# Reordering the head of a recommender kernel, and moving layer 3 within its steady loop

## The chip, the cores and the metric

The kernel runs on one core of one Trainium2 chip. The metric is the device time of one execution in microseconds (us). Three runs of the kernel before took 58.49, 58.65 and 59.15 us; their median, 58.65 us, is the time before.

## The reference

For 2,048 pairs of a user and an item, the kernel fetches one row of 256 floats from each of two tables and scores the pair. The core of the reference is:

```
ue = user_emb[user];  ie = item_emb[item]
x0 = concatenate([ue, ie])                  # 2048 x 512
x1 = x0 * (x0 @ cw1)[:, None] + x0
x2 = x0 * (x1 @ cw2)[:, None] + x1
h  = relu(x0 @ dW1 + db1)                   # 512 -> 256
h  = relu(h @ dW2 + db2)                    # 256 -> 128
h  = relu(h @ dW3 + db3)                    # 128 -> 64
out = concatenate([x2, h]) @ Wo + bo        # one score per pair
```

All of it is in 32-bit floats.

## The kernel before, in words

**Tiling.** The 2,048 rows are 16 tiles of 128, and two tiles make a pair, p = 0 to 7 (`LAST` is 7). Tiles 0 and 1 are the early tiles (`EARLY` is 2); they have functions of their own that treat the user half and the item half of a tile apart (`table` 0 and 1, two chunks of 128 columns each). Every engine has one instruction stream, written out by hand, and the streams meet only at semaphores. So an instruction runs after all that stands before it on its engine and after its semaphores.

**One tile's way.** GpSimd (POOL) issues two indirect DMAs that gather the user and item rows into `x` (L181, for t from 1; the first user gather is L170). They are issued one behind another. From tile 2 on they also wait until ScalarE (ACT) has prefilled that tile of `x` with the table's last row (`fill`, L208). TensorE (PE) transposes the tile by four matmuls against the identity (`transpose_tile`, L438; for early tiles `transpose_early`, L426). ACT copies the result from PSUM into `xT_hi`, rounded to a shorter float (`hi_of`, L212; `early_hi_of`, L216). VectorE (DVE) subtracts, which gives the remainder `xT_lo` (`lo_of`, L289; `early_lo_of`, L295). Layer 1 is then three products for each of four chunks: hi by hi and hi by lo weights in `layer1_hi` (L463 and L464, eight matmuls of 260 columns for a tile), and lo by hi weights in `layer1_lo` (L469, four matmuls). In all of them the transposed tile is the stationary operand, so the first weight load of `layer1_hi` waits for ACT's copy. For early tiles the same lines are L449, L450 and L455. Four more columns of the weights give the products with `cw1`, `cw2` and `Wo`.

ACT keeps the result as `h1` (`keep_h1`, L221); PE transposes that into `hT_bank` (`transpose_h1`, L480, two transposes a tile). DVE splits it per pair with the bias in it (`split_h1`, L334 and L338). PE does layer 2 for the pair (`layer2`, L491, L492, L495), ACT applies bias and relu (`keep_h2`, L229), and PE does layer 3 (`layer3`, L506, two products that the trace shows as four instructions). DVE adds b3 and forms the score's deep part (`add_b3`, `deep_scores`). The last pair has shorter functions of its own (L517, L530, L537). Its second half gets b3 from a product of a row of ones with the bias, in PSUM (`spread_b3_last`, L521, one row deep and 64 columns), before layer 3 is added on top.

**The steady loop on PE.** Iteration p, from 2 to 7, issues: `transpose_h1(2p-2)`, `layer3(p-2)`, half of `layer1_hi(2p)`, `transpose_h1(2p-1)`, the other half, `transpose_tile(2p+1)`, `layer1_lo(2p)`, `layer2(p-1)`, `layer1_hi(2p+1)`, `transpose_tile(2p+2)`, `layer1_lo(2p+1)`. So between the transposes of an even tile and `layer1_hi` of that tile stand the lo product of the tile before, two transposes of `h1`, and layer 3.

**The head.** PE keeps itself busy with products of ones (`keep_warm`, L541) until the first gathers have landed. Besides the early tiles it must do some small things once: turn the biases b1 and b2 into columns (`biases_to_columns`, L408), spread b3, the deep part of `Wo` and `bo` over all partitions (`spread_tail_row`, L399, one row deep), and multiply b1 into layer 2 (`fold_b1`, L415). The item half of tile 0 waits for a merge on DVE (L314). The trace of before shows L408 and L399 at 10.5 us and L415 at 13.9 us. The layer 2 weights are issued on SP's queue (L155) once the first early transpose is done.

Of the kernel before, what the change touches and what calls it, by code (L numbers as in the profile page):

```python
# [14 lines left out]
def recommender(nc, user_ids, item_ids, user_emb, item_emb, cw1, cw2,  # L15
                dW1, db1, dW2, db2, dW3, db3, Wo, bo, scores):
    f32, f32r, i32 = mybir.dt.float32, mybir.dt.float32r, mybir.dt.int32
    ALU, ACT = mybir.AluOpType, mybir.ActivationFunctionType
# [11 lines left out]
    C2 = H1 // P  # L30
    TABLES = (user_emb, item_emb)
    LAST = PAIRS - 1
# [8 lines left out]
    with ExitStack() as ctx:  # L41
# [154 lines left out]
        @block.scalar  # L196
        def _(act):
            last = item_emb.shape[0] - 1
            act.dma_start(ids[:, 1, :], item_ids.rearrange("(p t) -> p t", t=TILES)).then_inc(ids_landed[1], 16)
            act.wait_ge(end_row_zeroed, 1)  # L200
            act.dma_start(end_row[0:1, 1, :], item_emb[last:last + 1, :]).then_inc(end_row_landed[1], 16)
            act.dma_start(w1[:, 0:CH, :], dW1[0:HALF, :].rearrange("(c p) n -> p c n", p=P)).then_inc(w1_landed[0], 16)
            act.dma_start(w1[:, CH:C1, :], dW1[HALF:D, :].rearrange("(c p) n -> p c n", p=P)).then_inc(w1_landed[1], 16)
            act.preload_act_table(ACT.Relu)

            def fill(t):
                if t < TILES:
                    nc.scalar.activation(x[:, t, :, :], end_rows[:, :, :], ACT.Copy).then_inc(filled, 1)  # L208

            def hi_of(t):  # L210
                act.wait_ge(xT_done, t - EARLY + 1)
                nc.scalar.activation(xT_hi[:, t, :, :], tp[t % 2][:, :], ACT.Copy).then_inc(hi_ready, 1)  # L212

            def early_hi_of(t, table):
                act.wait_ge(early_T_done, 2 * t + table + 1)
                nc.scalar.activation(xT_hi[:, t, table * CH:(table + 1) * CH, :], early_bank[2 * t + table][:, 0:HALF],  # L216
                                     ACT.Copy).then_inc(early_hi_ready, 1)

            def keep_h1(t):
                act.wait_ge(h1_done, t + 1)  # L220
                nc.scalar.activation(h1[:, t, :], h1p[t % 2][:, 0:W], ACT.Copy).then_inc(h1_kept, 1)  # L221

            def keep_h2(p):
                act.wait_ge(h2_done, p + 1)
                if p == 0:
                    act.wait_ge(b2_ready, 1)
                if p >= 2:
                    act.wait_ge(h3_done, p - 1)
                nc.scalar.activation(h2[:, p % 2, :], h2p, ACT.Relu, bias=b2_folded[:, 0:1]).then_inc(h2_ready, 1)  # L229

            for table in range(2):
                act.wait_ge(end_spread, table + 1)
                nc.scalar.activation(end_rows[:, table, :], endp[table], ACT.Copy).then_inc(end_kept, 1)
                act.wait_ge(end_kept, table + 1)
                nc.scalar.activation(x[:, 1, table, :], end_rows[:, table, :], ACT.Copy).then_inc(x1_filled, 1)
            act.wait_ge(w1_landed[1], 16)
            nc.scalar.activation(w1_hi[:, CH:C1, 0:H1], w1[:, CH:C1, :], ACT.Copy).then_inc(w1_item_hi_ready, 1)
            fill(2)
            early_hi_of(0, 0)
            early_hi_of(0, 1)  # L240
            fill(3)
            early_hi_of(1, 0)
            keep_h1(0)
            early_hi_of(1, 1)
            fill(4)
            act.wait_ge(w2_landed, 16)
            nc.scalar.activation(w2_hi[:, :, :], w2[:, :, :], ACT.Copy).then_inc(w2_hi_ready, 1)
            fill(5)
            for p in range(1, PAIRS):
                hi_of(2 * p)  # L250
                keep_h1(2 * p - 1)
                fill(2 * p + 4)
                hi_of(2 * p + 1)
                keep_h1(2 * p)
                fill(2 * p + 5)
                keep_h2(p - 1)
            act.wait_ge(h1_done, TILES)
            for cols in (slice(0, P), slice(P, W)):
                nc.scalar.activation(h1[:, TILES - 1, cols], h1p[(TILES - 1) % 2][:, cols], ACT.Copy).then_inc(h1_last_kept, 1)  # L259
            for s in range(S):  # L260
                act.wait_ge(h2_last_done, s + 1)
                act.wait_ge(h3_done, LAST - 1)
                nc.scalar.activation(h2[:, LAST % 2, s * P:(s + 1) * P], h2_last[s], ACT.Relu,
                                     bias=b2_folded[:, 0:1]).then_inc(h2_last_ready, 1)

        @block.vector
        def _(dve):
# [24 lines left out]
            def early_lo_of(t, table):  # L292
                dve.wait_ge(early_hi_ready, 2 * t + table + 1)
                chunks = slice(table * CH, (table + 1) * CH)
                nc.vector.tensor_tensor(xT_lo[:, t, chunks, :], early_bank[2 * t + table][:, 0:HALF].rearrange("p (c n) -> p c n", c=CH),  # L295
                                        xT_hi[:, t, chunks, :].bitcast(f32), ALU.subtract).then_inc(early_lo_ready, 1)
# [17 lines left out]
            nc.vector.scalar_tensor_tensor(x[:, 0, 1, :], end_rows[:, 1, :], at_end[:, 0:1], x[:, 0, 1, :],  # L314
                                           ALU.mult, ALU.add).then_inc(merged, 1)
            early_lo_of(0, 0)
            early_lo_of(0, 1)
            early_lo_of(1, 0)
            dve.wait_ge(biasT_done, 1)
            nc.vector.tensor_copy(bias[:, :], biasp).then_inc(bias_ready, 1)  # L320
            dve.wait_ge(tail_spread, 1)
            nc.vector.tensor_copy(tail_rows[:, :], tailp).then_inc(tail_kept, 1)
            dve.wait_ge(bias_ready, 1)
            nc.vector.tensor_scalar(neg_b1[:, :], bias[:, 0:C2], -1.0, None, ALU.mult).then_inc(neg_b1_ready, 1)
            early_lo_of(1, 1)
            dve.wait_ge(w2_hi_ready, 1)
            nc.vector.tensor_tensor(w2_lo[:, :, :], w2[:, :, :], w2_hi[:, :, :].bitcast(f32), ALU.subtract).then_inc(w2_lo_ready, 1)
# [59 lines left out]
        def _(pe):  # L387
# [30 lines left out]
            def transpose_early(t, table):  # L418
                if t == 0 and table == 1:
                    pe.wait_ge(merged, 1)  # L420
                else:
                    pe.wait_ge(x_landed[t][table], 16)
                if t == 1:
                    pe.wait_ge(end_kept, 2)
                for c in range(CH):
                    last = nc.tensor.transpose(early_bank[2 * t + table][:, c * P:(c + 1) * P], x[:, t, table, c * P:(c + 1) * P], ident[:, :])  # L426
                last.then_inc(early_T_done, 1)
# [13 lines left out]
            def early_layer1_hi(t, table):  # L441
                if t == 0:
                    pe.wait_ge(w1_lo_ready, table + 1)
                    pe.wait_ge(cols_lo_ready, 1)
                else:
                    pe.wait_ge(end_kept, 2)
                pe.wait_ge(early_hi_ready, 2 * t + table + 1)
                for c in range(table * CH, (table + 1) * CH):
                    mm(h1p[t][:, 0:W], xT_hi[:, t, c, :], w1_hi[:, c, :], start=(c == 0), stop=False)  # L449
                    mm(h1p[t][:, 0:W], xT_hi[:, t, c, :], w1_lo[:, c, :], start=False, stop=False)  # L450
# [67 lines left out]
                                        ident[:, :]).then_inc(hT_last_done, 1)  # L518

            def spread_b3_last():  # L520
                mm(h3_last[1], ones[0:1, :], b3_row, start=True, stop=False)  # L521

            def layer2_last(s):
# [15 lines left out]
            def keep_warm(n):  # L539
                for _ in range(n):  # L540
                    mm(h3_bank[:, 0:N], dense[:, 0:P], dense[:, :], start=True, stop=True)  # L541
# [6 lines left out]
            vectors_to_columns()  # L548
            keep_warm(10)
            transpose_early(0, 0)  # L550
            keep_warm(1)
            transpose_early(0, 1)
            early_layer1_hi(0, 0)
            early_layer1_hi(0, 1)
            transpose_early(1, 0)
            early_layer1_lo(0, 0)
            early_layer1_lo(0, 1)
            biases_to_columns()
            spread_tail_row()
            early_layer1_hi(1, 0)  # L560
            transpose_early(1, 1)
            early_layer1_lo(1, 0)
            early_layer1_hi(1, 1)
            transpose_tile(2)
            early_layer1_lo(1, 1)
            for p in range(1, PAIRS):
                transpose_h1(2 * p - 2)
                if p == 1:
                    fold_b1()
                if p >= 2:  # L570
                    layer3(p - 2)
                layer1_hi(2 * p, range(CH))
                transpose_h1(2 * p - 1)
                layer1_hi(2 * p, range(CH, C1))
                transpose_tile(2 * p + 1)
                if p == LAST:
                    spread_b3_last()
                layer1_lo(2 * p)
                layer2(p - 1)
                layer1_hi(2 * p + 1, range(C1))  # L580
                if p < LAST:
                    transpose_tile(2 * p + 2)
                layer1_lo(2 * p + 1)
# [28 lines left out]
```

## Time and profile before

| what | value |
|---|---|
| median of three runs | 58.65 us (58.49 to 59.15) |
| the profiled execution | 58.86 us, of which the span of the profile is 57.0 us |
| PE busy (matmuls) | 51.8 us, 91% of the span |
| PEld busy (weight loads) | 48.4 us, 85% |
| DVE, ACT, POOL busy | 33.7, 29.2 and 34.9 us |
| the chain that ended last | PE 80%, DMA 8%, issue 4%, DVE 2%, ACT 1% |
| layer 3 (L506) | 28 instructions, 3.9 us busy |
| ACT's copies: fill L208, hi L212, keep h1 L221 | 627, 598 and 383 ns each |
| POOL's item gathers (L181, 16 of them) | 1028 ns each, with 4.9 us of idle ahead of them in all, so some 1.3 us from one gather to the next |
| TensorE's granted clock | 0.992 of full speed over the span |

A row of the timeline begins with start and duration in us. A matmul's duration includes its way through the array, so the next one starts long before it ends: what a matmul costs PE is the distance from its start to the start of the next. Rows of several instructions (x2, x4) are given from the first start to the last end. An idle time is noted only where one is seen between a modelled end and the next start, so short waits of PE do not show as idle.

### The profile page before, as it was taken

The numbers are of one execution on the slowest core, as the hardware profiler recorded it, in microseconds if no ns is written. First come the engines' busy times: TensorE is split into PE (matmuls) and PEld (weight loads), VectorE is DVE, ScalarE is ACT, GpSimd is POOL, SyncE is SP. The second block draws the span as 40 slices with busy tenths as digits, with TensorE's granted clock in tenths as the row PEclk, the third lists the DMA queues.
The fourth block names the chain that finished last, engine by engine and source line by source line (L and its number), as shares of the span: only waits on it lengthen the run. The fifth ranks groups of instructions, "written<-read, shape, count | busy, mean of one in ns | idle before, by whom it ended". The sixth has DMA issues, their size and how long they took to land.

```text
span 57.0 us, 1169 instructions
## 1 busy us (share of the span) xinstructions
PE 51.8 (91%) x404; PEld 48.4 (85%) x404; DVE 33.7 (59%) x113; ACT 29.2 (51%) x65; POOL 34.9 (61%) x43
## 2 busy tenths in 40 slices
PE   1999479979999999999999999999999999999930
PEld 1784258869999999999999999999999999899720
DVE  4356863632694269546934891599169736944760
ACT  0099826569556627490938193648506360543500
POOL 6167777776777777777776777777777600001600
PEclk9999999999999999999999999999999999999996
DMA  0175304000000010000000000000000000000000
GB/s 0 16 233 175 62 15 128 20 15 16 8 15 10 15 26 13 11 13 20 10 10 13 19 10 16 11 17 16 17 11 10 16 12 11 0 0 0 0 0 6
DMA packets 2974, 1.45 MB, mean 25 GB/s; under 512 B 1747, under 2 KB 2846, under 8 KB 2969
## 3 DMA queue, kind: packets, MB, share of 16 engines
q0 software_dynamic: 1536, 0.66, 5.7%
q10 hardware_dynamic: 690, 0.53, 3.1%
q1 hardware_dynamic: 742, 0.19, 1.4%
q8 instruction: 3, 0.05, 0.4%
q14 instruction: 3, 0.02, 0.1%
HBM read 4.91 MB, written 0.01 MB: 86 GB/s over the span
## 4 chain that ended last, share of the span: by engine, by line
PE 80%; DMA 8%; issue 4%; DVE 2%; ACT 1%; POOL 0%; DVEq 0%
PE h1p L463 13%; PE h1p L469 12%; PE h1p L464 12%; PE tp L438 11%; PE hT_bank L480 5%; PE h_bank L506 5%; DMA x<-L_rec_item_emb,row_ids 5%; PE h_bank L495 3%; DMA ids<-r_user 3%; PE h_bank L492 3%; PE h_bank L491 3%; PE h1p L449 3%; PE h1p L450 2%; PE h1p L455 1%; PE h_bank L530 1%
## 5 line engine op out<-in xcount | busy, mean ns | idle before, releaser
L181 POOL DMA_INDIRECT x<-L_rec_item_emb,row_ids x16 | 16.4, 1028 | 4.9 <-issue 4.9
L181 POOL DMA_INDIRECT x<-L_rec_user_emb,row_ids x15 | 15.0, 998 | 4.6 <-issue 4.6
L212 ACT ACTIVATE xT_hi<-tp 128x512 fp32r<-128x512 f32 x14 | 8.4, 598 | 15.8 <-PE tp L438 15.8
L463 PE MATMUL h1p<-w_hi,xT_hi 128*128 128x260 f32 x56 | 15.5, 304 | 0.0
L289 DVE TENSOR_TENSOR xT_lo<-tp,xT_hi 128x512 fp32r<-128x512 f32 x14 | 9.6, 685 | 9.1 <-ACT xT_hi L212 9.1
L464 PE MATMUL h1p<-w_lo,xT_hi 128*128 128x260 f32 x56 | 14.4, 283 | 0.0
L464 PEld LDWEIGHTS h1p<-w_lo,xT_hi 128*128 128x128 f32 x56 | 10.6, 190 | 0.0
L463 PEld LDWEIGHTS h1p<-w_hi,xT_hi 128*128 128x128 f32 x56 | 10.6, 189 | 0.0
L469 PE MATMUL h1p<-w_hi,xT_lo 128*128 128x260 f32 x56 | 10.1, 302 | 0.0
L208 ACT ACTIVATE x<-end_rows 128x512 f32<-128x512 f32 x14 | 8.8, 627 | 0.0
L438 PE MATMUL tp<-ident,x 128*128 128x128 f32 x56 | 8.4, 272 | 0.0
L334 DVE TENSOR_SCALAR h_hi<-hT_bank,neg_b 128x256 fp32r<-128x256 f32 x14 | 6.1, 479 | 3.5 <-PE hT_bank L480 3.5
L469 PEld LDWEIGHTS h1p<-w_hi,xT_lo 128*128 128x128 f32 x56 | 7.6, 189 | 0.1
L438 PEld LDWEIGHTS tp<-ident,x 128*128 128x128 f32 x56 | 6.5, 140 | 0.0
L338 DVE SCALAR_TENSOR_TENSOR h_lo<-hT_bank,neg_b,h_hi 128x256 fp32r<-128x256 f32 x14 | 6.1, 474 | 0.0
L221 ACT ACTIVATE h<-h1p 128x260 f32<-128x260 f32 x15 | 5.7, 383 | 0.5 <-PE h1p L469 0.4
L480 PE MATMUL hT_bank<-ident,h 128*128 128x128 f32 x28 | 5.3, 272 | 0.0
L541 PE MATMUL h_bank<-dense 128*128 128x256 bf16 x20 | 3.6, 338 | 1.2 <-DVE dense L268 1.2
L187 POOL TENSOR_SCALAR plus<-h 128x32 f32<-128x32 f32 x1 | 0.3, 306 | 7.1 <-ACT h L259 7.1
L506 PE MATMUL h_bank<-w,h 128*128 128x64 f32 x28 | 3.9, 262 | 0.0
L506 PEld LDWEIGHTS h_bank<-w,h 128*128 128x128 f32 x28 | 3.7, 191 | 0.0
L541 PEld LDWEIGHTS h_bank<-dense 128*128 128x128 bf16 x20 | 2.2, 118 | 1.7 <-DVE dense L268 1.2
(105 smaller groups left out, 75.4 us busy)
## 6 DMA issues: line engine op xcount, KB each, us to landing
w<-L_rec_dW ACTq DMA_DIRECT2D x2, 256.0 KB, 3.1
x<-L_rec_user_emb,row_ids POOLq DMA_INDIRECT x16, 2.5
x<-L_rec_item_emb,row_ids POOLq DMA_INDIRECT x16, 2.4
w<-L_rec_dW SPq DMA_DIRECT2D x1, 128.0 KB, 2.1
vec_rows<-L_rec_cw SPq DMA_DIRECT2D x2, 2.0 KB
w<-L_rec_dW SPq DMA_DIRECT2D x1, 32.0 KB, 1.9
ids<-r_item ACTq DMA_DIRECT2D x1, 8.0 KB, 1.9
ids<-r_user SPq DMA_DIRECT2D x1, 8.0 KB, 1.8
```

The lines of the kernel that those rows point to most:

```text
L181: pool.indirect_dma_start(out=x[:, t, table, :], out_offset=None, in_=TABLES[table], in_offset=bass.IndirectOffsetOnAxis(ap=row_ids[:, tab ...
L208: nc.scalar.activation(x[:, t, :, :], end_rows[:, :, :], ACT.Copy).then_inc(filled, 1)
L212: nc.scalar.activation(xT_hi[:, t, :, :], tp[t % 2][:, :], ACT.Copy).then_inc(hi_ready, 1)
L289: nc.vector.tensor_tensor(xT_lo[:, t, :, :], tp[t % 2][:, :].rearrange("p (c n) -> p c n", c=C1), xT_hi[:, t, :, :].bitcast(f32), ALU.subt ...
L334: nc.vector.tensor_scalar(h1_hi[:, p % 2, n, :], hTp[:, n * N:(n + 1) * N], neg_b1[:, n:n + 1], None, ALU.max).then_inc(h1_hi_ready, 1)
L338: nc.vector.scalar_tensor_tensor(h1_lo[:, p % 2, n, :], hTp[:, n * N:(n + 1) * N], neg_b1[:, n:n + 1], h1_hi[:, p % 2, n, :].bitcast(f32), ...
L438: last = nc.tensor.transpose(tp[t % 2][:, wc * P:(wc + 1) * P], x[:, t, table, c * P:(c + 1) * P], ident[:, :])
L463: mm(h1p[t % 2][:, 0:W], xT_hi[:, t, c, :], w1_hi[:, c, :], start=(c == 0), stop=False)
L464: mm(h1p[t % 2][:, 0:W], xT_hi[:, t, c, :], w1_lo[:, c, :], start=False, stop=False)
L469: last = mm(h1p[t % 2][:, 0:W], xT_lo[:, t, c, :], w1_hi[:, c, :], start=False, stop=(c == C1 - 1))
L480: last = nc.tensor.transpose(hTp[:, n * N + s * P:n * N + (s + 1) * P], h1[:, t, n * P:(n + 1) * P], ident[:, :])
L506: last = mm(h3p[:, s * H3:(s + 1) * H3], h2[:, p % 2, s * P:(s + 1) * P], w3[:, :], start=True, stop=True)
```

## The change

On PE, `biases_to_columns` and `spread_tail_row` move up between the transposes of tile 0's halves, where one `keep_warm` product is taken out. `transpose_early(1, 0)` moves ahead of `early_layer1_hi(0, 1)`. `transpose_h1(0)` and `fold_b1` move from the loop's first iteration to a place ahead of `early_layer1_hi(1, 1)`. `early_layer1_lo(1, 1)` and then `spread_b3_last` come ahead of `transpose_tile(2)`; the latter comes from the last iteration and gets a wait for the early lo copies. In the loop, `layer3(p-2)` moves from behind `transpose_h1(2p-2)` to a place just ahead of `transpose_tile(2p+1)`. ACT does tile 1's user half ahead of `fill(3)`, and `fill(4)` behind the copy of the layer 2 weights. DVE does the bias copy, the negated b1 and the tail row between its early lo copies.

```diff
@@ ScalarE
             early_hi_of(0, 1)
+            early_hi_of(1, 0)
             fill(3)
-            early_hi_of(1, 0)
             keep_h1(0)
             early_hi_of(1, 1)
-            fill(4)
             act.wait_ge(w2_landed, 16)
             nc.scalar.activation(w2_hi[:, :, :], w2[:, :, :], ACT.Copy).then_inc(w2_hi_ready, 1)
+            fill(4)
             fill(5)
@@ VectorE
             early_lo_of(0, 0)
-            early_lo_of(0, 1)
-            early_lo_of(1, 0)
             dve.wait_ge(biasT_done, 1)
             nc.vector.tensor_copy(bias[:, :], biasp).then_inc(bias_ready, 1)
+            dve.wait_ge(bias_ready, 1)
+            nc.vector.tensor_scalar(neg_b1[:, :], bias[:, 0:C2], -1.0, None, ALU.mult).then_inc(neg_b1_ready, 1)
+            early_lo_of(0, 1)
             dve.wait_ge(tail_spread, 1)
             nc.vector.tensor_copy(tail_rows[:, :], tailp).then_inc(tail_kept, 1)
-            dve.wait_ge(bias_ready, 1)
-            nc.vector.tensor_scalar(neg_b1[:, :], bias[:, 0:C2], -1.0, None, ALU.mult).then_inc(neg_b1_ready, 1)
+            early_lo_of(1, 0)
             early_lo_of(1, 1)
@@ TensorE
             def spread_b3_last():
+                pe.wait_ge(early_lo_ready, 2 * EARLY)
                 mm(h3_last[1], ones[0:1, :], b3_row, start=True, stop=False)
...
             transpose_early(0, 0)
-            keep_warm(1)
+            biases_to_columns()
+            spread_tail_row()
             transpose_early(0, 1)
             early_layer1_hi(0, 0)
+            transpose_early(1, 0)
             early_layer1_hi(0, 1)
-            transpose_early(1, 0)
             early_layer1_lo(0, 0)
             early_layer1_lo(0, 1)
-            biases_to_columns()
-            spread_tail_row()
             early_layer1_hi(1, 0)
             transpose_early(1, 1)
             early_layer1_lo(1, 0)
+            transpose_h1(0)
+            fold_b1()
             early_layer1_hi(1, 1)
+            early_layer1_lo(1, 1)
+            spread_b3_last()
             transpose_tile(2)
-            early_layer1_lo(1, 1)
             for p in range(1, PAIRS):
-                transpose_h1(2 * p - 2)
-                if p == 1:
-                    fold_b1()
                 if p >= 2:
-                    layer3(p - 2)
+                    transpose_h1(2 * p - 2)
                 layer1_hi(2 * p, range(CH))
                 transpose_h1(2 * p - 1)
                 layer1_hi(2 * p, range(CH, C1))
+                if p >= 2:
+                    layer3(p - 2)
                 transpose_tile(2 * p + 1)
-                if p == LAST:
-                    spread_b3_last()
                 layer1_lo(2 * p)
```

## Rows read from the trace of the kernel before

**Rows 1.** Timeline of PE (start, duration, engine, line, operation), steady loop, p = 6.
```profile
39.89 0.60 PE L438 MATMUL tp<-ident,x 128*128 128x128 f32 x4
40.81 0.38 PE L480 MATMUL hT_bank<-ident,h 128*128 128x128 f32 x2
41.03 0.56 PE L506 MATMUL h_bank<-w,h 128*128 128x64 f32 x4
41.39 0.37 PE L463 MATMUL h1p<-w_hi,xT_hi 128*128 128x260 f32 x1
...
41.96 0.38 PE L480 MATMUL hT_bank<-ident,h 128*128 128x128 f32 x2
42.09 0.37 PE L463 MATMUL h1p<-w_hi,xT_hi 128*128 128x260 f32 x1
...
42.67 0.60 PE L438 MATMUL tp<-ident,x 128*128 128x128 f32 x4
...
44.31 0.28 PE L463 MATMUL h1p<-w_hi,xT_hi 128*128 128x260 f32 x1
```
**Rows 2.** Timeline of ACT, the hi copy of tile 12.
```profile
40.53 0.60 ACT L212 ACTIVATE xT_hi<-tp 128x512 fp32r<-128x512 f32 x1 [0.87 <-PE tp L438]
```
**Rows 3.** Timeline of PE, the head.
```profile
7.26 0.44 PE L426 MATMUL tp<-ident,x 128*128 128x128 f32 x2 [0.92 <-DMA x<-L_rec_user_emb,row_ids]
...
8.10 0.44 PE L426 MATMUL tp<-ident,x 128*128 128x128 f32 x2 [0.29 <-DVE x L314]
...
9.11 0.36 PE L449 MATMUL h1p<-w_hi,xT_hi 128*128 128x260 f32 x1
...
10.46 0.22 PE L408 MATMUL h_bank<-ident,bias_rows 3*128 3x3 f32 x1
...
10.93 0.39 PE L449 MATMUL h1p<-w_hi,xT_hi 128*128 128x260 f32 x1
...
12.46 0.36 PE L449 MATMUL h1p<-w_hi,xT_hi 128*128 128x260 f32 x1 [0.33 <-ACT xT_hi L216]
...
13.02 0.60 PE L438 MATMUL tp<-ident,x 128*128 128x128 f32 x4
...
13.92 0.50 PE L415 MATMUL h_bank<-bias,w 128*128 128x1 f32 x4
14.40 0.36 PE L463 MATMUL h1p<-w_hi,xT_hi 128*128 128x260 f32 x1
```
**Rows 4.** Timeline of ACT, the hi copy of tile 2.
```profile
13.66 0.60 ACT L212 ACTIVATE xT_hi<-tp 128x512 fp32r<-128x512 f32 x1
```
**Rows 5.** Tile x, GpSimd, 10.5 to 10.6 us: issue (10.52) to landing, tile 2's item gather.
```profile
DMA to landing us min/median/max: 2.4/2.4/2.4
```
**Rows 6.** Tile x, GpSimd, 6.4 to 6.5 us: issue (6.42) to landing, tile 1's user gather.
```profile
DMA to landing us min/median/max: 2.5/2.5/2.5
```
**Rows 7.** Timeline of SP: issue of layer 2's weights.
```profile
7.73 0.41 SPq L155 DMA_DIRECT2D w<-L_rec_dW  x1
```
**Rows 8.** Page, DMA issues: the same, KB and us to landing.
```profile
w<-L_rec_dW SPq DMA_DIRECT2D x1, 128.0 KB, 2.1
```
**Rows 9.** Timeline of PE, p = 7, around the spreading of b3.
```profile
48.04 0.60 PE L438 MATMUL tp<-ident,x 128*128 128x128 f32 x4
48.58 0.43 PE L521 MATMUL spare_bank<-tail_row,ones 1*128 1x64 f32 x2
...
50.23 0.28 PE L463 MATMUL h1p<-w_hi,xT_hi 128*128 128x260 f32 x1
```
**Rows 10.** Chain of waits in order of time (start, us, what): end of layer 2.
```profile
22.66 0.27 PE h_bank L495 x2
...
50.15 0.24 PE h_bank L495 x2
```
**Rows 11.** Timeline of PE, the tail: layer 3 with transposes behind it.
```profile
51.89 0.56 PE L506 MATMUL h_bank<-w,h 128*128 128x64 f32 x4
52.28 0.28 PE L517 MATMUL h1p<-ident,h 128*128 128x128 f32 x1
```

## The prediction

> **What bounds the kernel now.** I read the page first: PE is busy for 91% of the span, and the chain that ended last is PE for 80%. The timeline of PE then shows why. From about 12.5 us to the tail its matmuls follow one another with hardly an idle note, in a period of 5.37 us per pair of tiles (odd tiles' transposes at 42.67 and 48.04) [rows 1, 9]. So in that stretch the end is the sum of PE's starts: work taken out shortens the kernel only there, and any new wait lengthens it. Before 12.5 us PE has holes. They can take in work at no cost, but work put into them brings a gain only if nothing else holds the next tile.
>
> **The margin that the loop lives on.** Tile 12's transposes start at 39.89, and `layer1_hi` of that tile at 41.39, so 1.50 us later [rows 1]. Meanwhile ACT copies the tile: its copy starts at 40.53 (0.64 behind the transposes) and takes 0.60, to 41.13 [rows 2]. How long after ACT's end PE can begin is seen at tile 2, where PE has nothing else left: the transposes start at 13.02 [rows 3], the copy runs from 13.66 to 14.26 [rows 4], the matmul starts at 14.40 [rows 3]. That is 0.14 from ACT to PE and 1.38 from transposes to `layer1_hi`. In the loop the margin is thus only 1.50 − 1.38 = 0.12 us, and layer 3 stands inside it.
>
> **Part 1, layer 3 moved in the loop (six times, p = 2 to 7).** Now: `h1` transposes 40.81, layer 3 at 41.03, `layer1_hi` at 41.39 [rows 1]. Without layer 3 between them the order is that of 41.96 and 42.09, so 0.13 [rows 1], and `layer1_hi` would be due at 40.94. It cannot start before 39.89 + 1.38 = 41.27. So moving layer 3 takes 41.39 − 40.94 = 0.45 from this place, but PE gets only 0.12 of it and stands still for 0.33. The other 0.33 is lost, as layer 3 is then done later, ahead of the odd tile's transposes. Its price there: before other transposes it takes 52.28 − 51.89 = 0.39 in the tail [rows 11]; the way from matmuls of layer 1 to such a group costs no more than now, since the transposes stand there already. Bounds of that price: 0.36, what it takes ahead of layer 1 (41.03 to 41.39), and 0.49, with 0.10 on top, as the b3 product stands at 48.58, 0.10 behind the slot after the four transposes (two take 41.03 − 40.81 = 0.22, so four from 48.04 end at 48.48) [rows 1, 9]. I take 0.39, whose neighbour behind is the same. Per pair: −0.12 + 0.39 = +0.27; six times, **+1.62 us** (bounds 1.44 and 2.22).
>
> Beside this row the Trainium skill has a price, "TensorE: Matmul & The Clock Gate", section "LDWEIGHTS (loading the stationary operand)": a load of weights takes its columns divided by 1.2 ns each, so 107 ns for 128, whatever streams behind it. By that, layer 3's four instructions would take 0.43 rather than the rows' 0.39, and this term 0.24 more; the rows show shorter, and I keep them.
>
> What the move gives: DVE can split `h1` one layer 3 earlier relative to `layer2`. The end of layer 2 takes 0.27 in the chain where it waits a little and 0.24 where it doesn't [rows 10]. That is 0.03 for the five pairs p = 2 to 6: **−0.15 us**. All other users of layer 3 have time: `add_b3` stands behind `lo_of(2p+1)` on DVE and so starts later than layer 3's end in either place, and `keep_h2` needs a layer 3 of an iteration before.
>
> **Part 2, b3 for the last pair out of the loop.** From tile 15's transposes to the next `layer1_hi` it is 50.23 − 48.04 = 2.19 with the b3 product at 48.58 [rows 9]; for tile 13, without it, 44.31 − 42.67 = 1.64 [rows 1]. **−0.55 us**, on the path. Two small matmuls cost this much as PE changes from 128 rows to one and back. (Bounds: 0.43, the record's own length, and 0.58, with one small wait of layer 2 gone too.)
>
> **Part 3, the head.** I lay PE's starts out anew with distances from rows. Tile 0's user half is transposed at 7.26; the item half waits for DVE's merge until 8.10 [rows 3], and two transposes take 0.22. In between L408 and L399 fit: they took from 10.46 to 10.93, 0.47 [rows 3], so from 7.48 to 7.95; their inputs are the head's earliest small DMAs, issued ahead of the layer 2 weights. This takes at least 0.47 out of the later stream; if the cover were gone, as much would return. The DVE copies behind them sit in idle time ahead of `xT_lo` copies that PE wants over half a microsecond later. Then `layer1_hi` of tile 0's user half ends its slots at about 8.8 to 8.9 (8.10, 0.13 for the transposes, four at 0.12 and the slower second start). Tile 1's user rows land at 6.42 + 2.5 = 8.92 [rows 6], the transposes start at about 9.0 and `early_layer1_hi(0, 1)` at 9.13 in place of 9.11. Four such matmuls behind transposes take 13.02 − 12.46 = 0.56 [rows 3], to 9.69; four lo products 0.48, to 10.17; four hi ones of tile 1 0.48, to 10.65; transposes of its item half there. Then 0.13 and two lo products (0.33), to 11.11; `transpose_h1(0)` 0.22; `fold_b1` at 11.33, whose weights landed at 7.73 + 2.1 = 9.8 [rows 7, 8]. It takes about 0.40 (13.92 to just under 14.40), to 11.73. The hole before `early_layer1_hi(1, 1)`, which the row at 12.46 marks with 0.33 idle, is filled: ACT's copy for it runs about 11.05 to 11.43. It ends at 12.29, its lo products at 12.53.
>
> So far 0.7 us are won, and here they stop. `spread_b3_last` is paid now, 0.46 to 0.55, and takes PE to 13.0 to 13.1. And tile 2's item rows land at 10.52 + 2.4 = 12.92 [rows 5]: its item half could not be transposed before about 12.97. The transposes of tile 2 thus start at 13.0 to 13.1, in place of 13.02. Behind them the order goes straight to `layer1_hi(2)`, which has to wait the same 1.38 for the copy and starts at 14.40 as before. What used to stand in this wait (lo products, `h1` transposes, fold) is gone from it: the head's gain becomes an idle 0.9 us there. POOL gathers on without a pause, since ACT's later `fill(4)` is done by about 12.5, two microseconds ahead of its gather (three steps of 1.3 behind the one at 10.52, so 14.4). **0.0 us**; bounds −0.27 (PE a little quicker than my layout, the user half early, the item half right at the landing, 13.24 to 12.97) and +0.1.
>
> **Sum.** +1.62 − 0.15 − 0.55 + 0.0 = **+0.92 us**. The profiled execution took 58.86 us (span 57.0), so it would give 59.78; it lies 0.21 above the median. On the median of 58.65 I forecast **59.5 us**, the plain sum's 59.57 rounded down, since the head's bounds reach further towards a gain.
>
> **Rivals.** A change of under 1% (0.59 us) can't be told from none here.
> (a) *The head gives its 0.27.* Everything else as forecast: 59.3, near the 1% line. For it: the early slots have slack of some hundredths each, and POOL's cadence doesn't hold tile 3. Against: the b3 product ends my layout later than the landing. Chance 0.17.
> (b) *No stall at the handoff*, on the other side. If `layer1_hi(2p)` could begin right behind the `h1` transposes, 1.05 behind the tile's transposes instead of 1.38, the move would cost 0.39 − 0.45 = −0.06 a pair. Sum: −0.36 − 0.15 − 0.55 = −1.06, **57.6 us**. It decides at one place: whether ACT's copy is done 0.91 behind the transposes' start. Rows 2 and 4 have it end 1.24 behind it, both times, and nothing in the change shortens it. Chance 0.05.
> (c) *Layer 3 is dearer ahead of transposes*, 0.49: six times 0.10 more, **60.1**. Against: the neighbouring row with 0.39. Chance 0.07.
> (d) *The clock falls in the new idle time at 13.5 to 14.4.* PE's matmuls at half rate for a pair would cost some 2.7 us: **62**. The granted clock is 0.992 over the span, though PE is idle for 0.92 ahead of 7.26 [rows 3], where warming products stand before it. The Trainium skill, "TensorE: Matmul & The Clock Gate", section "HAM oscillation — how this bites in real kernels", says idle gaps between bursts of matmuls can bring the clock back to half rate, over and over; the trace of before has no such fall around its idle time of that length. Chance 0.02.
>
> **Chances and range.** Forecast 0.69, rivals 0.17, 0.05, 0.07, 0.02. Slower by over 1% means above 59.24: nine tenths of the forecast, half of (a), all of (c) and (d), 0.79; I say 0.78. Within 1%: 0.16. Faster: 0.06. The range 59.0 to 60.2 takes in (a), most of the bounds of layer 3's price, and holds (c), and leaves out (b) and (d).
>
> **What would show it.** Timeline of PE: from an even tile's transposes to its `layer1_hi` 1.38 instead of 1.50, with 0.33 between the `h1` transposes' 0.13 slot and the matmul; pair period near 5.62 instead of 5.37; layer 3 at 0.39 ahead of the odd transposes; 1.64 or a little less at tile 15. Tile 2's transposes at 13.0 and `layer1_hi(2)` at 14.4, with nothing between. If the period stays at or below 5.37, part 1 is wrong; if `layer1_hi(2)` starts before 14.1, part 3 is.

## The result and the profile after

The changed kernel took 59.64 us (median of four runs, 59.58 to 59.79), against 58.57 us for the kernel before on the same chip (58.28 to 59.15). The ratio is 1.0174, 95% interval 1.0093 to 1.0255: slower, and 0.14 us above the forecast of 59.5; the two medians differ by 1.07. The profiled spans are 58.0 and 57.0 us. The granted clock is the same, 0.991 and 0.992. Some executions of a kernel come out over 1.5% above its fastest; all ratios here leave them out.

First the steady loop, in the timeline of PE of the changed kernel, p = 6; it answers to [rows 1].

```profile
40.92 0.60 PE L438 MATMUL tp<-ident,x 128*128 128x128 f32 x4
...
41.83 0.38 PE L480 MATMUL hT_bank<-ident,h 128*128 128x128 f32 x2
42.30 0.36 PE L463 MATMUL h1p<-w_hi,xT_hi 128*128 128x260 f32 x1
...
43.56 0.55 PE L506 MATMUL h_bank<-w,h 128*128 128x64 f32 x4
43.95 0.61 PE L438 MATMUL tp<-ident,x 128*128 128x128 f32 x4
...
49.58 0.61 PE L438 MATMUL tp<-ident,x 128*128 128x128 f32 x4
...
51.20 0.28 PE L463 MATMUL h1p<-w_hi,xT_hi 128*128 128x260 f32 x1
```

From the transposes of tile 12 to its `layer1_hi` there are now 1.38 us, where there were 1.50. The two `h1` transposes start 0.47 ahead of the matmul, though 0.13 is all they need: PE stands for 0.34. No idle note marks it, since the record of the transposes ends, as modelled, at 42.21. Layer 3 takes 0.39 in its new place (43.56 to 43.95). The period, 43.95 to 49.58, is 5.63 instead of 5.37. From tile 15's transposes to the next `layer1_hi` it is 1.62 instead of 2.19 [rows 9].

ACT's copy of tile 12, in the timeline of ACT, answers to [rows 2]:

```profile
41.55 0.60 ACT L212 ACTIVATE xT_hi<-tp 128x512 fp32r<-128x512 f32 x1 [0.83 <-PE tp L438]
```

It ends at 42.15, and PE begins 0.15 later. The copy is as long as before. What has changed is who comes last: in the kernel before, PE began 0.26 behind the copy's end, as it still had its own work to issue [rows 1, 2]; now it stands ready and begins at the soonest that the copy allows.

The head, in the timeline of PE of the changed kernel (compare [rows 3]):

```profile
7.74 0.22 PE L408 MATMUL h_bank<-ident,bias_rows 3*128 3x3 f32 x1
7.82 0.46 PE L399 MATMUL h_bank<-tail_row,ones 1*128 1x129 f32 x2
8.22 0.44 PE L426 MATMUL tp<-ident,x 128*128 128x128 f32 x2
...
11.43 0.50 PE L415 MATMUL h_bank<-bias,w 128*128 128x1 f32 x4
11.79 0.37 PE L449 MATMUL h1p<-w_hi,xT_hi 128*128 128x260 f32 x1
...
12.70 0.43 PE L522 MATMUL spare_bank<-tail_row,ones 1*128 1x64 f32 x2
13.06 0.66 PE L438 MATMUL tp<-ident,x 128*128 128x128 f32 x4
14.49 0.36 PE L463 MATMUL h1p<-w_hi,xT_hi 128*128 128x260 f32 x1 [0.78 <-ACT xT_hi L212]
```

The small products sit in what was idle, and the wait ahead of `early_layer1_hi(1, 1)` is gone: it starts at 11.79 instead of 12.46, so 0.67 us are won up to there. Then two lo products (0.34) and the b3 product (0.36) come ahead of tile 2's transposes, and these start at 13.06 (before: 13.02). What used to fill the time behind them is gone from there, so `layer1_hi(2)` starts at 14.49 (14.40), behind an idle time of 0.78 for ACT's copy. The won time has become a wait.

Put together: tile 2's transposes +0.04, from there to tile 3's +0.05, from tile 3's to tile 15's +1.45 (33.83 instead of 32.38), then −0.57. That is +0.97, and the span grew by 1.0.

### The profile page after: what moved, and what is told of

The parts are those of the page before. It is cut to its first block, busy times and chain, and to the rows that moved or that the text cites. A ratio compares the mean times of both kernels' runs of the same rounds, so it can differ in the third digit from the quotient of the medians.

```text
span 58.0 us, 1167 instructions
## 1 busy us (share of the span) xinstructions
PE 52.4 (90%) x403; PEld 48.0 (83%) x403; DVE 34.1 (59%) x113; ACT 29.1 (50%) x65; POOL 34.4 (59%) x43
## 2 busy tenths in 40 slices
DMA packets 2973, 1.45 MB, mean 25 GB/s; under 512 B 1746, under 2 KB 2845, under 8 KB 2968
## 4 chain that ended last, share of the span: by engine, by line
PE 80%; DMA 10%; issue 2%; ACT 2%; DVE 1%; DVEq 0%
PE h1p L463 14%; PE h1p L464 12%; PE h1p L469 12%; PE tp L438 11%; DMA x<-L_rec_user_emb,row_ids 7%; PE hT_bank L480 5%; PE h_bank L506 5%; PE h_bank L495 3%; DMA ids<-r_user 3%; PE h_bank L491 3%; PE h_bank L492 3%; PE h1p L449 2%; PE h1p L450 2%; PE h1p L455 2%; PE tp L426 1%
## 5 line engine op out<-in xcount | busy, mean ns | idle before, releaser
L181 POOL DMA_INDIRECT x<-L_rec_item_emb,row_ids x16 | 16.0, 998 | 4.9 <-issue 4.9
L181 POOL DMA_INDIRECT x<-L_rec_user_emb,row_ids x15 | 15.0, 998 | 4.6 <-issue 3.7
L463 PE MATMUL h1p<-w_hi,xT_hi 128*128 128x260 f32 x56 | 15.4, 302 | 1.3 <-ACT xT_hi L212 0.8
L463 PEld LDWEIGHTS h1p<-w_hi,xT_hi 128*128 128x128 f32 x56 | 10.5, 188 | 2.7 <-issue 2.7
L464 PEld LDWEIGHTS h1p<-w_lo,xT_hi 128*128 128x128 f32 x56 | 10.6, 189 | 0.0
```

The lines of the kernel that those rows point to most:

```text
L181: pool.indirect_dma_start(out=x[:, t, table, :], out_offset=None, in_=TABLES[table], in_offset=bass.IndirectOffsetOnAxis(ap=row_ids[:, tab ...
L463: mm(h1p[t % 2][:, 0:W], xT_hi[:, t, c, :], w1_hi[:, c, :], start=(c == 0), stop=False)
L464: mm(h1p[t % 2][:, 0:W], xT_hi[:, t, c, :], w1_lo[:, c, :], start=False, stop=False)
```

## The experiments

The kernel before ran beside each group; its medians there were 58.8 and 58.83 us. The ratios below are to it.

**Layer 3 back (e1).** The changed kernel with one edit undone:

```diff
                 if p >= 2:
                     transpose_h1(2 * p - 2)
+                    layer3(p - 2)
                 layer1_hi(2 * p, range(CH))
...
-                if p >= 2:
-                    layer3(p - 2)
                 transpose_tile(2 * p + 1)
```

> The changed kernel with layer 3 back in its old place, right behind transpose_h1(2p-2); all else of the change stays. My theory (the move of layer 3 bares ACT's copy, 0.33 us per pair, and is the whole loss): 1.44 us less than the changed kernel, so about 58.1, that is 0.5 under the kernel before (the b3 product out of the loop gives 0.55, the head nothing); pair period 5.37 again, layer1_hi of even tiles 1.50 behind their transposes. Rival (the loss comes from the reordered head, and layer 3 costs the same in either place): it stays near 59.5.

Measured: 58.36 us, ratio 0.992 (0.989 to 0.995). The loss is gone and the rest of the change is a small gain. The timeline of its PE shows the old order with the old distances:

```profile
40.00 0.60 PE L438 MATMUL tp<-ident,x 128*128 128x128 f32 x4
...
41.13 0.56 PE L506 MATMUL h_bank<-w,h 128*128 128x64 f32 x4
...
42.77 0.60 PE L438 MATMUL tp<-ident,x 128*128 128x128 f32 x4
...
48.15 0.60 PE L438 MATMUL tp<-ident,x 128*128 128x128 f32 x4
```

42.77 to 48.15 is 5.38. By the two ratios, each to the kernel before on its own chip, this kernel is 2.5% or 1.5 us below the changed one (1.3 us by the medians); the trace of the changed kernel had 1.45 for the loop.

**Layer 3 alone (e2).** The kernel before with that one move, so the mirror image of e1.

> The kernel before with the move of layer 3 alone (to just ahead of transpose_tile(2p+1)). Theory: 6 x 0.27 less 0.03 for each of six pairs, +1.44 us over the kernel before, about 60.0; even tiles' layer1_hi at 1.38 behind their transposes, pair period 5.62. Rival (the loss is the head's): 58.6, no change.

Measured: 60.30 us, ratio 1.0248 (1.019 to 1.0307), 1.5 us above the kernel before; the theory had 1.44. The rival, that the loss is the head's, had 58.6. Its timeline of PE, p = 3:

```profile
23.94 0.60 PE L438 MATMUL tp<-ident,x 128*128 128x128 f32 x4
24.86 0.38 PE L480 MATMUL hT_bank<-ident,h 128*128 128x128 f32 x2
25.32 0.36 PE L463 MATMUL h1p<-w_hi,xT_hi 128*128 128x260 f32 x1
...
26.59 0.55 PE L506 MATMUL h_bank<-w,h 128*128 128x64 f32 x4
26.98 0.61 PE L438 MATMUL tp<-ident,x 128*128 128x128 f32 x4
```

Again 1.38, and 0.39 for layer 3. The loss needs nothing of the head.

**The copy cut in two (e4).** Both kernels above show where PE waits, not for what. This one leaves layer 3 in its new place and shortens ACT's copy on the path:

```diff
-                nc.scalar.activation(xT_hi[:, t, :, :], tp[t % 2][:, :], ACT.Copy).then_inc(hi_ready, 1)
+                if t % 2:
+                    nc.scalar.activation(xT_hi[:, t, :, :], tp[t % 2][:, :], ACT.Copy).then_inc(hi_ready, 1)
+                else:
+                    nc.scalar.activation(xT_hi[:, t, 0:CH, :], tp[t % 2][:, 0:HALF], ACT.Copy).then_inc(hi_half_ready, 1)
+                    nc.scalar.activation(xT_hi[:, t, CH:C1, :], tp[t % 2][:, HALF:D], ACT.Copy).then_inc(hi_ready, 1)
```

`layer1_hi` of the first two chunks of an even tile waits for `hi_half_ready`. DVE's subtraction still waits for both halves.

> The changed kernel (layer 3 stays in its new place), with ACT's hi copy of each even tile cut into a user half and an item half of 128x256; the first half of layer1_hi waits for the first alone. Theory (the length of that copy is what PE waits for): layer1_hi of even tiles starts 0.64 + 0.38 + 0.14 = 1.16 behind their transposes instead of 1.38, 0.22 less for each of seven even tiles from tile 2 on, 1.5 us in all, about 58.1. Rival (PE waits for something else there, such as the kept h1 or a free PSUM bank, or for a fixed cost of the handoff): 59.6 or more, since ACT has one instruction more per pair.

Measured: four runs, one at 58.12 us, the forecast's time, and three at 59.24 to 59.28. The loop did what the theory says. Timeline of its PE, p = 7:

```profile
46.23 0.60 PE L444 MATMUL tp<-ident,x 128*128 128x128 f32 x4
47.14 0.39 PE L489 MATMUL hT_bank<-ident,h 128*128 128x128 f32 x2
47.40 0.36 PE L472 MATMUL h1p<-w_hi,xT_hi 128*128 128x260 f32 x1
```

1.17 from transposes to `layer1_hi` instead of 1.38, and 1.16 or 1.17 at every even tile from 6 to 14. ACT's half copy takes 0.38 to 0.39 instead of 0.60. The wait is thus shorter by what the copy is shorter, so the length of the copy is what PE waits for. But the profiled execution, at 59.28, lost 0.94 us once, at tile 4, where the distance is 2.11 (same view):

```profile
18.23 0.38 PE L444 MATMUL tp<-ident,x 128*128 128x128 f32 x2
19.34 0.44 PE L444 MATMUL tp<-ident,x 128*128 128x128 f32 x2 [0.73 <-DMA x<-L_rec_item_emb,row_ids]
...
20.34 0.36 PE L472 MATMUL h1p<-w_hi,xT_hi 128*128 128x260 f32 x1
```

The item rows of tile 4 came late, 3.9 us after their issue at 15.42. The view of the DMA queues of that kernel, from 15.5 to 19.3 us, has a row that the same stretch of the kernel before has not, a fetch of instructions (packets, MB, share of the 16 DMA engines' time):

```profile
q0 software_dynamic: 144, 0.06, 6.6%
q8 instruction: 1, 0.02, 1.6%
```

That the other two runs near 59.25 lost their time in the same way is likely and not shown.

**Tile 2 sooner (e3).** In e1 PE still waits for tile 2's copy. Here two pieces of work move behind its transposes:

```diff
+            transpose_tile(2)
             early_layer1_lo(1, 1)
             spread_b3_last()
-            transpose_tile(2)
```

> As the kernel with layer 3 back, and transpose_tile(2) ahead of early_layer1_lo(1, 1) and spread_b3_last, so that these two fill PE's wait for ACT's copy of tile 2. If the b3 product and the lo products ahead of it set the start of tile 2's transposes: they start at about 12.5 instead of 13.06, layer1_hi(2) at 13.9 instead of 14.49, and the time is 0.55 less than with layer 3 back alone, about 57.5. If the landing of tile 2's item rows sets it (12.92 in the trace of before, as the prediction had it): 12.97 at the soonest for the item half, and about 0.1 to 0.2 less, 57.9.

Measured: 57.76 us, ratio 0.983 (0.9781 to 0.9879), the first version whose interval lies wholly more than 1% under the kernel before. It is 0.60 below e1's median. Timeline of its PE:

```profile
12.24 0.77 PE L438 MATMUL tp<-ident,x 128*128 128x128 f32 x4
12.77 0.49 PE L455 MATMUL h1p<-w_hi,xT_lo 128*128 128x260 f32 x2
13.19 0.43 PE L522 MATMUL spare_bank<-tail_row,ones 1*128 1x64 f32 x2
13.79 0.36 PE L463 MATMUL h1p<-w_hi,xT_hi 128*128 128x260 f32 x1 [0.18 <-ACT xT_hi L212]
```

`layer1_hi(2)` starts 0.70 sooner than in the changed kernel, for the same work. The first idea of the two is borne out: the transposes start at 12.24, and the gain on e1 is 0.60, near the 0.55 forecast for it, where the rival had 0.1 to 0.2. The landing shows all the same. The record of the four transposes is 0.77 long instead of 0.60: the item half starts at 12.57, when its rows had just landed (issued at 10.12, 2.4 us).

**The b3 product back in the loop (e5).** Layer 3 in its old place as in e1, and `spread_b3_last` back ahead of `layer1_lo(14)`, so that of the change only the reordered head is left.

> The changed kernel with layer 3 in its old place and the b3 product for the last tile back in the last iteration, ahead of layer1_lo(14): the reordered head alone. If the b3 product is what held tile 2's transposes in the changed kernel (12.70 to 13.06 there): they start at 12.70, or right at the landing of their item rows (12.4 to 12.9), the head gives 0.3 to 0.4, and the b3 product costs its 0.55 in the loop again: 0.15 to 0.25 slower than with layer 3 back alone, 58.2 to 58.5. If the head gives nothing whatever stands there (as the prediction's landing had it): 0.5 slower than that, 58.8, the time of the kernel before.

Measured: 58.49 us, ratio 0.9932 (0.9906 to 0.9958). Timeline of its PE:

```profile
12.46 0.40 PE L455 MATMUL h1p<-w_hi,xT_lo 128*128 128x260 f32 x2
12.70 0.60 PE L438 MATMUL tp<-ident,x 128*128 128x128 f32 x4
14.08 0.36 PE L463 MATMUL h1p<-w_hi,xT_hi 128*128 128x260 f32 x1 [0.78 <-ACT xT_hi L212]
```

Without the b3 product, tile 2's transposes start at 12.70, right behind the lo products, with four in one row: the landing does not hold them. The head alone is worth 0.34 (the medians; 58.49 against 58.83 on the same chip). The b3 product out of the loop adds about 0.1 to that at most (58.36 for e1 on another chip; the intervals of the two ratios overlap, so the 0.1 is not shown). Most of what it saves at the end it costs here: `layer1_hi(2)` starts at 14.55 in e1 and at 14.08 in e5.

**Fewer warming products (e6).** The cut copy again, with `keep_warm(10)` made `keep_warm(4)`, meant to shift the fetch.

> The kernel with the split copy of even tiles, with 4 warming products instead of 10 ahead of the first early transposes. In that kernel's profile tile 4's item gather landed 3.9 us after its issue instead of 2.4, as a fetch of instructions of 16 KB ran over the DMA engines from 17.3 us on, and PE stood 0.8 us. If that fetch comes when PE has reached a certain place in its program, twelve instructions fewer ahead of it put it about 0.7 us later, where it meets tile 5's user gather, which has time: 58.1, and tile 4's transposes in one row of four. Rival (the fetch and the late landing have nothing to do with PE's place, or the late landing is not the fetch's): 59.2 again in most runs.

Measured: one run at 58.15 us, the others 59.73, 59.83 and 61.29. It doesn't answer its question, as something larger came in. (The fetch fell at 20.2 in the profiled execution, 2.9 later than in e4, and tile 4's transposes stand in one row of four; but PE was 1.5 later as well.) Timeline of PE of this kernel, and then its windows view (after the window and its length: PE, PEld, DVE, ACT and POOL busy with counts, granted clock, DMA share, GB/s):

```profile
5.13 1.03 PE L551 MATMUL h_bank<-dense 128*128 128x256 bf16 x4
7.38 0.44 PE L432 MATMUL tp<-ident,x 128*128 128x128 f32 x2 [1.22 <-DMA x<-L_rec_user_emb,row_ids]
```

```profile
8.00:9.00 1.00, 1.00 (x9) 0.88 (x9) 0.67 (x4) 0.54 (x2) 0.88 (x1) 1.00 0.14 27
9.00:10.00 1.00, 1.00 (x8) 0.93 (x7) 0.79 (x3) 0.68 (x3) 0.82 (x1) 0.75 0.67 171
10.00:11.00 1.00, 1.00 (x7) 1.00 (x6) 0.26 (x1) 0.32 (x1) 0.69 (x2) 0.50 0.08 13
11.00:12.00 1.00, 1.00 (x7) 1.00 (x7) 0.00 (x0) 0.39 (x1) 0.70 (x2) 0.50 0.08 20
12.00:13.00 1.00, 1.00 (x7) 1.00 (x6) 0.17 (x1) 0.58 (x2) 0.79 (x1) 0.54 0.11 21
13.00:14.00 1.00, 1.00 (x11) 1.00 (x10) 0.59 (x2) 1.00 (x3) 0.91 (x1) 1.00 0.11 23
```

From about 9.5 to 12.9 us the clock was granted at 0.50, the 1.2 GHz level, although PE was busy throughout that time. Ahead of it PE had run the four products and then stood for 1.22 us, up to 7.38. Tile 2's transposes start at 14.61 instead of 13.08 in the kernel with ten, so 1.5 us. This is one execution. The run at 58.15 had a granted clock of 1.00 over its whole span, so four products do not bring the fall every time; the other two lay at 0.971 and 0.937.

**Tile 2's copy cut (e7), and e3 again.** On top of e3, ACT's copy of tile 2 alone is cut as in e4.

> The kernel with layer 3 back and tile 2's transposes sooner, with ACT's copy of tile 2 alone cut into two of 128x256, and the first half of layer1_hi(2) waiting for the first. Theory (ACT's copy is what PE still waits for there, 0.18 idle ahead of 13.79): up to 0.2 less than without the cut, 57.6. Rival (the b3 product's end at 13.6 binds by then): the same time within 0.05.

> The kernel with layer 3 back and tile 2's transposes sooner once more, beside the cut copy on the same chip: 57.7 to 57.8, the same as the first time, if that time is stable.

Measured: 57.82 us for e7, ratio 0.9807 (0.978 to 0.9834), and 58.11 for e3 with a ratio of 0.9834 (0.9793 to 0.9874). Without the longest two of its six runs e3 has 57.84, and e7 without its longest 57.81. So the cut copy isn't shown to be better, as its rival had it, and e3's gain stands on a second chip, though not its 57.7 to 57.8 in every run. In e7's trace `layer1_hi(2)` starts at 13.57, 0.22 sooner than in e3's, which the theory allows; but behind it tile 4's transposes wait 0.65 for their rows, whose gather took 3.2 us. In the second trace of e3 they wait too. The view of tile `x` for the one item gather issued at 15.4 us gives in e3's two traces, the first and the second:

```profile
DMA to landing us min/median/max: 2.4/2.4/2.4
```

```profile
DMA to landing us min/median/max: 3.2/3.2/3.2
```

And in the second trace's timeline of PE:

```profile
17.76 0.38 PE L438 MATMUL tp<-ident,x 128*128 128x128 f32 x2
18.65 0.44 PE L438 MATMUL tp<-ident,x 128*128 128x128 f32 x2 [0.50 <-DMA x<-L_rec_item_emb,row_ids]
```

Against 17.75 with all four in one row in the first, for the same kernel. From these transposes to `layer1_hi(4)` it is 2.23 there and 1.49 in the first, so 0.74 of the 0.84 us between the two profiled executions (58.49 and 57.65) lie here. The head's further gain runs into the gathers: these rows are due at 15.4 + 2.4 = 17.8, hardly ahead of their use, and most of any lateness is paid.

## Why the prediction was right, and where it was not

**The handoff.** Right, and the cause is shown from three sides: taking the move back removes the loss (e1), the move alone makes it (e2), and a shorter copy shortens the wait by what the copy is shorter (e4, 1.17 against 1.38). The prediction's 1.38, which came from the one place where PE had nothing left to do, holds in all six iterations (1.37 or 1.38). Per pair it had +0.27, less 0.03 in five of them, and the traces have +0.23 to +0.26, in all +1.45 for a forecast of +1.47.

**Layer 3's price in the new place.** 0.39 from its start to that of the transposes, as taken from [rows 11], so rival (c) falls. The way from `layer1_hi` to the odd tile's transposes grew by 0.37 to 0.39 in the six iterations. By the load time of the Trainium skill ("TensorE: Matmul & The Clock Gate", section "LDWEIGHTS (loading the stationary operand)"), an estimate, it would have been 0.43; the measurement decides.

**The b3 product out of the loop.** Forecast 0.55, measured 0.57, the small wait of layer 2 in it. The prediction gave a change between 128 rows and one as the reason for so high a price. The traces bear that out in part. Where this product stands right ahead of tile 2's transposes, their record is 0.66 long and ACT's copy starts 0.69 behind them (changed kernel, e1, e4, e6); without it (the kernel before, e2, e5) it is 0.60 and 0.64. And it starts 0.10 behind the slot ahead of it (two lo products at 0.12 from 12.36, then 12.70), while `fold_b1`, as small but 128 rows deep, follows the `h1` transposes without such a gap (11.21 to 11.43, two at 0.11). No run changed the depth alone.

**The head.** The number, 0.0, was right within 0.09 (14.49 against 14.40), but one of the two reasons given for it failed. The prediction held that tile 2's item half could not be transposed before about 12.97, as its rows land then [rows 5]. In the changed kernel they were issued at 10.04 and there by 12.44; e5 transposes at 12.70 and e3 in part at 12.24. In the trace of before, two early item gathers occupied POOL for 1.26 and 1.20 us rather than 1.00, and all gathers behind them stood half a microsecond later. Timeline of POOL, the kernel before:

```profile
4.86 1.26 POOL L181 DMA_INDIRECT x<-L_rec_item_emb,row_ids  x1 [0.31 <-issue]
7.72 1.20 POOL L181 DMA_INDIRECT x<-L_rec_item_emb,row_ids  x1 [0.31 <-issue]
10.52 0.99 POOL L181 DMA_INDIRECT x<-L_rec_item_emb,row_ids  x1 [0.30 <-issue]
```

In e2, whose head is that of the kernel before, the gathers of L181 ahead of this one occupied POOL for 0.99 to 1.01, and the row that answers to the third reads:

```profile
9.92 0.99 POOL L181 DMA_INDIRECT x<-L_rec_item_emb,row_ids  x1 [0.30 <-issue]
```

So it is not the new head that brings the rows sooner: the prediction took one execution's landing for a fixed time. What held tile 2 in the changed kernel was PE's own order, the lo products and then the b3 product, which the layout also had (12.53, then 13.0 to 13.1; measured 12.70, 13.06). It was luck that the two limits lay within 0.1 us of each other, so that the wrong one didn't move the sum. But it hid a gain: the head gives 0.34 without the b3 product (e5), and with two pieces moved behind the transposes e3 lies 0.6 below e1.

**The rivals.** (a), a head that gives 0.27, did not happen in this kernel, though e5 shows the 0.27 and more to be there. (b), no stall, is excluded by the six waits. (d), the falling clock, did not happen with the warming products as they are: the clock is 1.00 around the idle 0.78. The Trainium skill's remark that idle gaps between bursts of matmuls can bring the half rate back ("TensorE: Matmul & The Clock Gate", section "HAM oscillation — how this bites in real kernels"), cited there, agrees with the profiled execution of e6. In it four warming products and an idle time of 1.22 us were followed by the lower level. Which of the two brought it is not shown, as both changed together.

**The size.** Forecast +0.92 on the profiled execution; the two profiled executions took 58.86 and 59.79 us, +0.93. Added up from the traces it is +0.97, and the rest lies mainly in the head's 0.09. The agreement to a hundredth is luck.

## What to carry to other kernels

Before work is moved out from between a producer's last operation and its consumer, find the distance that the handoff needs, at a place where the consumer has nothing else, and compare it with the distance now: here the slack was 0.12 us and the work moved was 0.45, so three quarters of it became a wait, six times. The same number tells where work should go: into such waits. Work saved ahead of a wait is not saved. With layer 3 back in its old place, moving two pieces across one line took e3 from 0.8% to 1.7% under the kernel before. And a landing time read from one execution is an arrival that varies, not a bound.

## What the runs showed of the hardware

When instructions are fetched over the DMA engines, a gather in flight mostly lands late. The trace of the kernel before has three fetches of 16 KB; around the first, from 20.6 us on, its queues read (view of the DMA queues, 20 to 23.1 us):

```profile
q0 software_dynamic: 135, 0.04, 8.1%
q8 instruction: 1, 0.02, 2.7%
```

The user gather issued at 19.64 landed after 3.4 us there, its neighbours after 2.4. In the first trace of e3 the fetch fell at 17.7 and the user gather of tile 5 took 3.4; in the second it fell at 16.4 and the item gather of tile 4 took 3.2; in e4 it fell at 17.3 and that item gather took 3.9. Only the item gather of tile 4 was needed at once. The time of the fetch differs between two executions of one kernel by 1.3 us, and what sets it stays open. All ten traces agree with this. Of the 270 gathers issued from 10 us on, 29 took 2.9 us or more, and during each of these a fetch began, of this queue or of a second one that carries shorter fetches. Of the twenty fetches of this queue before 37 us, nineteen had such a gather in flight; one, at 31.6 in the second trace of e3, left all gathers at 2.6 or less. That the fetch causes the lateness is still a reading of coincidences, as no run took the fetch away.

In e6's profiled execution the clock fell to its lower level not in PE's pause but after it, at about 9.5 us, while PE was fully busy again; from the pause up to there it was granted in full. The six products left out compute nothing that is used. In this execution their lack went with a loss of 1.5 us, more than the whole change under study, and in one run of four with none.
